# One-hots tile by tile and a moved spread in a four-layer graph network

**Trace summary.** How to read it: one execution, slowest core, us unless ns; L and a number is a source line. 1 busy time by engine, 2 the same in 40 slices (tenths; PEclk the granted TensorE clock), 3 DMA queues, 4 the chain that set the end, 5 groups by cost and what they waited for, 6 DMA issues and landing times. The chain is left out here.

```text
span 6705.2 us, 92997 instructions
## 1 busy us (share of the span) xinstructions
PE 5000.2 (75%) x29085; PEld 3395.7 (51%) x29088; DVE 3111.3 (46%) x7293; ACT 1698.3 (25%) x4273; POOL 2508.4 (37%) x2524
## 2 busy tenths in 40 slices
PE   3555776888887777777798999999999987334343
PEld 2334555777775676666444444444444444333333
DVE  5888996777775666666664212112111123111111
ACT  3006995444443333333102001001010012000000
POOL 0780004666654777777000000000000002777776
PEclk7658998999999999999899999999999998555555
DMA  3458997555553444444583553554545524111112
GB/s 116 155 164 276 327 327 213 144 145 145 145 133 98 123 127 122 121 122 115 192 297 113 192 194 131 195 186 137 192 151 173 195 74 173 51 51 52 51 51 56
DMA packets 460316, 1009.73 MB, mean 151 GB/s; under 512 B 66081, under 2 KB 309718, under 8 KB 449494
## 3 DMA queue, kind: packets, MB, share of 16 engines
q1 hardware_dynamic: 348454, 711.13, 31.8%
q0 software_dynamic: 111536, 293.76, 15.8%
HBM read 768.42 MB, written 236.21 MB: 150 GB/s over the span
## 5 line engine op out<-in xcount | busy, mean ns | idle before, releaser
L1863 POOL DMA_INDIRECT ring<-rows,stage x1428 | 1432.3, 1003 | 1202.0 <-ACT stage L1912 606.8
L1718 POOL DMA_INDIRECT ring<-rows,stage x808 | 797.7, 987 | 2716.5 <-ACT stage L1702 2470.5
L1365 PE MATMUL ps<-strip,trans_part 128*128 128x512 f16 (+1 forms) x8232 | 1606.3, 356 | 23.2 <-DVE trans_part L1282 23.2
L1937 PE MATMUL ps<-here,spread 128*128 x3264 | 936.7, 410 | 470.4 <-DVE ring L1895 438.7
L1365 PEld LDWEIGHTS ps<-strip,trans_part 128*128 128x128 bf16 x8232 | 756.5, 98 | 928.0 <-issue 77.2
L1769 PE MATMUL ps<-ring,mark 128*128 128x128 f32 x1616 | 414.7, 438 | 618.1 <-DMA ring<-rows,stage 616.8
L1937 PEld LDWEIGHTS ps<-here,spread 128*128 128x128 f32 x3264 | 562.8, 192 | 587.0 <-issue 542.2
L1895 DVE TENSOR_TENSOR ring<-ring,ps 128x512 f32<-128x512 f32 x816 | 560.7, 687 | 594.9 <-PE ps L1937 387.6
L1769 PEld LDWEIGHTS ps<-ring,mark 128*128 128x128 f32 x1616 | 357.1, 326 | 675.7 <-issue 675.7
L1955 PE MATMUL ps<-ring,mark 128*128 128x128 f32 x3264 | 686.6, 298 | 0.0
L1274 DVE TENSOR_TENSOR trans<-ps,be 128x512 f32<-128x512 f32 x96 | 66.4, 691 | 1186.5 <-PE ps L1355 1186.5
(11 more groups left out here) (339 smaller groups left out, 5369.7 us busy)
## 6 DMA issues: line engine op xcount, KB each, us to landing
strip<-adj SPq DMA_DIRECT2D x392, 800.0 KB, 4.3
adj<-piece SPq DMA_DIRECT2D x120, 640.0 KB, 4.0
locs<-loc_rows SPq DMA_DIRECT2D x420, 128.0 KB, 3.1
ahead<-ahead_piece SPq DMA_DIRECT2D x125, 320.0 KB, 4.1
back<-back_piece SPq DMA_DIRECT2D x125, 320.0 KB, 4.5
sheet<-ahead SPq DMA_DIRECT2D x25, 1600.0 KB, 7.7
sheet<-back SPq DMA_DIRECT2D x25, 1600.0 KB, 7.1
ring<-rows,stage POOLq DMA_INDIRECT x2236, 2.5
```

The costliest lines, as they stand in the source:

```text
L1365: last = eng.matmul(k.ps[:, b, 0:cols], part[:, (step * NW + w) % TABLES, m, t * D:(t + 1) * D], strip[:, at % RING, c0:c0 + cols], start= ...
L1718: eng.indirect_dma_start(ring[:, t, :], None, rows, bass.IndirectOffsetOnAxis(stage[:, t:t + 1], 0)).then_inc(s_full[q], 16)
L1863: eng.indirect_dma_start(ring[:, t, :], None, rows, bass.IndirectOffsetOnAxis(stage[:, t:t + 1], 0)).then_inc(s_full[q], 16)
L1937: last = eng.matmul(hid[:, j, :], spread[:, q, t * P:(t + 1) * P], here[:, bass.ds(cols[t] * 2, W2)], start=True, stop=True)
```

**Starting point.**

| what | before |
|---|---|
| median of 3 runs | 6689.49 us (6687.33 to 6699.69) |
| the profiled execution, its own time | 6706.94 us |
| its span | 6705.2 us |
| busy TensorE / VectorE / ScalarE / GpSimd | 5000.2 / 3111.3 / 1698.3 / 2508.4 us |
| gathers of both attention passes, L1863 | 1428, mean 1003 ns |
| gathers of the last stage, L1718 | 808, mean 987 ns |
| `mark` in the passes, L1885 | 408, mean 686 ns |
| `mark` in the last stage, L1729 | 202, mean 711 ns |
| `spread`, L1874 | 408, mean 522 ns |

**Reference program.**

```python
# first layer, in each of two steps
edge_feat = jnp.concatenate([h[src], h[dst]], axis=-1)
messages = _mlp2(edge_feat, msg_W1, msg_b1, msg_W2, msg_b2)
att = jax.nn.sigmoid(_mlp2(edge_feat, att_W1, att_b1, att_W2, att_b2))
aggregated = jax.ops.segment_sum(messages * att, dst, num_segments=num_nodes)
...
# last layer
xW = jnp.einsum('ni,rio->rno', x, W)
msg = xW[edge_type, src] * deg_inv[dst][:, None]
agg = jax.ops.segment_sum(msg, dst, num_segments=num_nodes)
return agg + x @ self_loop
```

**Modification.** In the attention passes the spread of the next quad moves from ahead of the one-hots to between the two sums of a quad. TensorE keeps the columns of several quads in four sets of registers, so each quad's columns are loaded once, in the body of an earlier quad, between the sums of its second and third tile; the wait for `mark` moves behind the first expand. In the second attention pass and the last stage the fp32 operation that makes four one-hots at once becomes four operations that read a bf16 copy of the numbers 0 to 127 and compare with a per-partition scalar.

```diff
 class Where:
-    def __init__(self, k, eng, table):
-        self.k, self.eng, self.table = k, eng, table
-        self.regs = [eng.alloc_register(f"where_{k.uid()}") for _ in range(2 * QUAD)]
+    def __init__(self, k, eng, table, quads=1):
+        self.eng, self.table = eng, table
+        while len(k.where_regs) < quads:
+            k.where_regs.append([eng.alloc_register(f"where_{k.uid()}") for _ in range(2 * QUAD)])
+        self.sets = k.where_regs[:quads]
...
 def last_pass(k, own, rows, loop, out):
...
+    lanes = k.sb("lanes", [P, P], BF16, own)
...
-                eng.scalar_tensor_tensor(mark[:, q, :, :], k.tile_no[:, 0:P].unsqueeze(1).to_broadcast([P, QUAD, P]), 0.0,
-                                         words[:, bass.ds(at, QUAD), D_LOC].unsqueeze(2).to_broadcast([P, QUAD, P]),
-                                         ALU.add, ALU.is_equal).then_inc(s_mark, 1)
+                for j in range(QUAD):
+                    last = eng.tensor_scalar(mark[:, q, j, :], lanes[:, :], words[:, bass.ds(at + j, 1), D_LOC], None, ALU.is_equal)
+                last.then_inc(s_mark, 1)
...
 def attention_pass(k, own, rows, here, w_att, b_att, early=None, loads=()):
...
-                    if q + 1 < NQ:
-                        spread_quad(i, q + 1, g + 1)
-                    elif not last:
-                        spread_quad(i + 1, 0, g + 1)
                     eng.wait_ge(s_done, g + 1)
-                    eng.scalar_tensor_tensor(mark[:, q, :, :], ...
+                    if early is None:
+                        for j in range(QUAD):
+                            marked = eng.tensor_scalar(mark[:, q, j, :], lanes[:, :], words[:, bass.ds(at + j, 1), D_LOC], None,
+                                                       ALU.is_equal)
+                    else:
+                        marked = eng.scalar_tensor_tensor(mark[:, q, :, :], ...
+                    marked.then_inc(s_mark, 1)
...
                             eng.scalar_tensor_tensor(ring[:, t, D:W2], ring[:, t, D:W2], 0.0, w_att[:, :], ALU.max, ALU.mult,
                                                      accum_out=dot[:, t:t + 1]).then_inc(s_dot, 1)
+                        if pair:
+                            continue
+                        if q + 1 < NQ:
+                            spread_quad(i, q + 1, g + 1)
+                        elif not last:
+                            spread_quad(i + 1, 0, g + 1)
...
-            tiles = Where(k, eng, k.where)
+            tiles = Where(k, eng, k.where, LAG + 2)
+            found = {}
...
-                    if more:
-                        ahead, _ = tiles.load(g + LAG)
-                    now, scalar = tiles.load(g)
+                    now, scalar = found[g]
                     if more:
                         eng.wait_ge(s_spread, g + (LAG + 1))
-                    eng.wait_ge(s_mark, g + 1)
                     for j in range(QUAD):
                         if more and j % 2 == 0:
-                            expand(g + LAG, (q + LAG) % NQ, j // 2, ahead)
+                            expand(g + LAG, (q + LAG) % NQ, j // 2, found[g + LAG][0])
+                        if j == 0:
+                            eng.wait_ge(s_mark, g + 1)
+                        if j == 2 and g + LAG + 1 < NT // QUAD:
+
+                            found[g + LAG + 1] = tiles.load(g + LAG + 1)
```

More of the change, by code:

```diff
@@ L66, in __init__ @@
         self.sems, self.used = {}, {}
+        self.where_regs = []
     def sb(self, name, shape, dt=F32, ctx=None):
@@ L1437 @@
 class Where:
-    def __init__(self, k, eng, table):
-        self.k, self.eng, self.table = k, eng, table
-        self.regs = [eng.alloc_register(f"where_{k.uid()}") for _ in range(2 * QUAD)]
+    def __init__(self, k, eng, table, quads=1):
[3 more added lines that the diff above has]
+        self.sets = k.where_regs[:quads]
     def load(self, quad):
-        self.eng.load(self.regs, self.table[0:1, bass.ds(quad, 1), :].rearrange("p g j -> p (g j)"))
-        col = [self.eng.snap(r, min_val=0, max_val=(NW - 1) * P) for r in self.regs[:QUAD]]
-        scalar = [self.eng.snap(r, min_val=COL, max_val=COL + 2 * NW - 2) for r in self.regs[QUAD:]]
+        regs = self.sets[quad % len(self.sets)]
+        self.eng.load(regs, self.table[0:1, bass.ds(quad, 1), :].rearrange("p g j -> p (g j)"))
+        col = [self.eng.snap(r, min_val=0, max_val=(NW - 1) * P) for r in regs[:QUAD]]
+        scalar = [self.eng.snap(r, min_val=COL, max_val=COL + 2 * NW - 2) for r in regs[QUAD:]]
         return col, scalar
@@ L1728, in quad @@
                 eng.wait_ge(s_done, i * RING + q + 1)
-                eng.scalar_tensor_tensor(mark[:, q, :, :], k.tile_no[:, 0:P].unsqueeze(1).to_broadcast([P, QUAD, P]), 0.0,
-                                         words[:, bass.ds(at, QUAD), D_LOC].unsqueeze(2).to_broadcast([P, QUAD, P]),
-                                         ALU.add, ALU.is_equal).then_inc(s_mark, 1)
+                for j in range(QUAD):
+                    last = eng.tensor_scalar(mark[:, q, j, :], lanes[:, :], words[:, bass.ds(at + j, 1), D_LOC], None, ALU.is_equal)
+                last.then_inc(s_mark, 1)
             c = Count(eng, s_dve)
+            c.step(eng.tensor_copy(lanes[:, :], k.tile_no[:, 0:P]))
             c.step(eng.tensor_scalar(k.deg[:, :], k.deg[:, :], 1.0, None, ALU.max))
@@ L1879, in body @@
                     at = i * in_body + q * QUAD
-                    if q + 1 < NQ:
-                        spread_quad(i, q + 1, g + 1)
-                    elif not last:
-                        spread_quad(i + 1, 0, g + 1)
                     eng.wait_ge(s_done, g + 1)
-                    eng.scalar_tensor_tensor(mark[:, q, :, :], k.tile_no[:, 0:P].unsqueeze(1).to_broadcast([P, QUAD, P]), 0.0,
-                                             words[:, bass.ds(at, QUAD), D_LOC].unsqueeze(2).to_broadcast([P, QUAD, P]),
-                                             ALU.add, ALU.is_equal).then_inc(s_mark, 1)
+                    if early is None:
[3 more added lines that the diff above has]
+                    else:
+                        marked = eng.scalar_tensor_tensor(mark[:, q, :, :], k.tile_no[:, 0:P].unsqueeze(1).to_broadcast([P, QUAD, P]),
+                                                          0.0, words[:, bass.ds(at, QUAD), D_LOC].unsqueeze(2).to_broadcast([P, QUAD, P]),
+                                                          ALU.add, ALU.is_equal)
+                    marked.then_inc(s_mark, 1)
                     eng.wait_ge(s_full[q], i * landed + landed)
@@ L1901, in body @@
                                                      accum_out=dot[:, t:t + 1]).then_inc(s_dot, 1)
+                        if pair:
[4 more added lines that the diff above has]
+                            spread_quad(i + 1, 0, g + 1)
             eng.memset(att[:, :, 1], 1.0).then_inc(s_set, 1)
+            eng.tensor_copy(lanes[:, :], k.tile_no[:, 0:P]).then_inc(s_set, 1)
+            eng.wait_ge(s_set, 2)
             eng.sem_inc(s_add, 1)
@@ L1967, in _ @@
                 eng.wait_ge(s_here, 16)
+            for g in range(LAG + 1):
+                found[g] = tiles.load(g)
             for g in range(LAG):
-                first, _ = tiles.load(g)
                 eng.wait_ge(s_spread, g + 1)
                 for pair in range(2):
-                    expand(g, g, pair, first)
+                    expand(g, g, pair, found[g][0])
             for i in range(bodies):
```

**Estimate beforehand.** The prediction took the VectorE-TensorE handover of one PSUM pair to bound the first pass, and GpSimd's gathers the second pass and last stage. Gains of 92 + 64 + 23 = 179 us gave 6510 us, range 6455 to 6590.

**Effect.** Run time went down by 2.6%.

The changed kernel takes 6521.35 us (median of 8 runs, 6519.73 to 6528.02) against 6693.82 us before (8 runs, 6687.33 to 6699.69). The ratio is 0.9743, 95% interval 0.9732 to 0.9754: 172 us, 2.6%, faster.

A forecast was written before the change was run, and what follows sets the result against it.

The forecast's parts named there:

- the loop between VectorE's add and TensorE's expand: First attention pass: the one PSUM pair of sums handed between VectorE and TensorE sets the limit; 92 us to gain.
- 0.45 us a quad for both moves together: First attention pass: taken off a quad of 4.55 us by moving the spread and the column loads; 92 us.
- gathers do not limit this pass: First attention pass: three gathers per quad at 0.959 us leave GpSimd idle about a third of 4.55 us.
- 4.05 was forecast: First attention pass: two rounds of 1.13 us expand plus 0.69 us add, and handovers, about 4.05 us a quad.
- each quad's first gather lengthened by the one-hot that runs when it starts: Second attention pass: first gather lasts 1.35 us, held up by VectorE; without the excess, 816 gathers give 64 us.
- a form like the spread's, which the traces do not show holding a gather: Second attention pass: single-tile one-hots take about the same VectorE time, in a form not seen holding gathers; 64 us.
- Forecast as 23 us: Last stage: gathers back to back, mean 0.987 us; 808 times 0.028 is 23 us.
- The way to a slower time: Second pass and last stage: new one-hots hold one more gather per quad by 0.4 us; about 6760 us; slower 0.04.

**Why the prediction was right, and where it was not.**

The time was forecast as 6510 us and measured as 6521.35 us, against 6693.82 before. The change eases two separate limits. In the first attention pass a quad's first expand no longer starts late behind two column loads, and VectorE makes the spread while it would wait: 90 us. In the second pass and the last stage GpSimd's gathers are no longer held for long by the 0.69 us one-hot operation: 59 and 35 us in the profiles; with the one-hots alone changed the median fell by 79 us, from 6691.76 to 6612.75 us.

**First attention pass: the loop between VectorE's add and TensorE's expand, 90 us.** The forecast took this loop, through the single PSUM pair of sums, as the limit, with 92 us to gain. That was right. Each quad's first expand began 0.64 us late because two column loads of 0.59 us each stood ahead of it in TensorE's queue, and VectorE made the spread on the path to the next add. The forecast booked 0.45 us a quad for both moves together and did not say how it divides. Moving the spread alone left the pass at 923.6 us (922.8 before): VectorE's waits of 0.31 and 0.76 us only changed places. Moving the column loads alone brought it to 850.3 us, and both to 832.9 us with the one-hots as before, 832.7 us with the whole change. The loads are the main part, and the spread is worth 18 us, but only once they are out of the way. That gathers do not limit this pass was right too: with the column loads moved alone its gathers took 645 us in sum, 58 us more than before, and the pass was 72.5 us shorter. The quad now takes 4.10 us where 4.05 was forecast.

**Second attention pass: gathers held by VectorE, 59 us.** The forecast read GpSimd as the limit, with each quad's first gather lengthened by the one-hot that runs when it starts, and 64 us to gain. Limit, meeting and size were right. In this pass of the trace before, 168 of the 178 gathers that had a one-hot running 0.135 us after their start lasted over 1.0 us (69 us beyond 0.946 us in sum), and none of the 271 that had the add running. A meeting is not enough, though: the one-hot has to start first. Here most of them had started 0.13 or 0.14 us before the gather (154 meetings, all held). In the first pass 163 gathers met a one-hot that started 0.01 to 0.03 us after them, and none of these lasted over 1.0 us. In the last stage 69 of 195 meetings were held, and none of the 111 in which the one-hot started later than 0.04 us before the gather.

The Trainium skill, SBUF: State Buffer, section on its two separate sides, says that a VectorE operation with two inputs in SBUF, against a GpSimd operation that reads SBUF, or one in a mode that uses two ports, shares a port pair with GpSimd: the engine that starts first has the pair for its whole instruction, and the other waits. The add, whose second input lies in PSUM, is not such an operation, and the trace agrees on it and on the order. It does not show the reverse: the one-hots that started just after a gather took 0.70 us, where others took 0.68, and did not wait for the gather's 0.95 us.

The pass is still bound by gathers: 816 of 0.963 us and 0.30 us between them make 1031 us of its 1033. Of these, 97 still last over 1.0 us; 43 of them met the spread and 40 the dot products.

The step that failed is the reason given for the one-hots' gain: that they take "a form like the spread's, which the traces do not show holding a gather". The trace before does show it: 33 of 33 gathers of the first pass that met a spread lasted over 1.0 us, for instance 1.11 us. So a form like the spread's does not by itself free the gathers; what counts most is that each operation is short. With four operations of the old form and two fp32 tensors, one per tile, the kernel took 6532.52 us, 11 us more than the change; with fp32 in place of bf16 numbers 6522.00 us, the same as the change. What the new form would gain without the cut, as one operation on four tiles, no run shows. Nor are the one-hots alone in this pass: with the spread moved and the one-hots left as they were it already took 1049 in place of 1092 us, since fewer gathers started under a one-hot and those that did were held for less (93 gathers, 17 us in sum, against 178 and 69). The gains do not add up: one-hots alone 56 us, the moved spread alone 43, the whole change 59.

**Last stage: the same hold, 35 us.** Forecast as 23 us. The mechanism was right and the size was off: the forecast took 0.959 us, the mean gather of the first pass, for one that nothing holds, and that mean had held gathers in it. An unhindered gather takes 0.944 us, so 808 times (0.987 - 0.944) is 35 us. With the one-hots alone changed the stage fell from 1042.7 to 1009.0 us. Of the 35 us, about 28 come from cutting the operation into four, and about 7 from one tensor source in place of two; the split is rough, since with the old one-hots this stage took from 1036.0 to 1045.2 us in four kernels.

**The way to a slower time**, that the new one-hots hold a further gather per quad, did not come: they run longer in sum (four take 0.87 us where one took 0.69), but only 1 of the last stage's 808 gathers exceeded 1.0 us.

The three stages make 184.5 us between the two profiles, and the medians differ by 172 us; the profiled execution of before was 13 us longer than its median. What in it was longer stays open.

**What to carry to other kernels.**

Where two engines hand one buffer to and fro, write down both halves of the loop: moving work on one side into a wait gains nothing while the other side starts late, and a register load ahead of a matmul can be such a late start. Where GpSimd issues gathers back to back, look at which VectorE operation is already running when the long ones start, and cut that operation into short ones, or move it, before looking for one with less work. Changes that shift the phase of two engines overlap in what they save, so their gains should be measured alone and together.

**What the runs showed of the hardware that was not expected.**

- A load of eight registers on TensorE's queue takes 0.59 us and stands in the order of the matmuls; with two in a row ahead of it an expand came 0.70 us after the end of the add that it waits for, and 0.25 us after it once they were moved (ends of the adds 1504.38 before and 1504.58 after).
- A gather of 0.944 us grew to as much as 1.466 us under one VectorE operation of 0.69 us, and to at most 1.064 us under four of 0.29 us.
- It matters which of the two starts first, by hundredths of a microsecond. In the first pass before, a one-hot that started 0.02 us after a gather left it at 0.95 us, where one that started 0.13 us before a gather in the second pass made it 1.35 us:

```profile
1509.77 0.95 POOL L1863 DMA_INDIRECT ring<-rows,stage  x1 [1.09 <-issue]
1509.79 0.70 DVE L1885 SCALAR_TENSOR_TENSOR mark<-tile_no,by_dst 128x512 f32<-128x512 f32 x1
...
2605.20 0.67 DVE L1885 SCALAR_TENSOR_TENSOR mark<-tile_no,by_dst 128x512 f32<-128x512 f32 x1
2605.33 1.35 POOL L1863 DMA_INDIRECT ring<-rows,stage  x1 [0.30 <-issue]
```

- Short one-source operations hardly hold gathers: in the last stage, of 196 gathers that met one-hots made tile by tile, 1 lasted over 1.0 us with one tensor source, and 63 with two. In the second pass of the changed kernel, where other operations run close by, it was 20 of 145.
- Longer one-source VectorE operations do hold them: in the second pass of the changed kernel 43 of 109 gathers that met the spread lasted over 1.0 us, as here in its timeline:

```profile
2505.20 0.48 DVE L1881 TENSOR_SCALAR spread<-locs,lane 128x512 f32<-128x512 bf16 x1
2505.43 1.07 POOL L1870 DMA_INDIRECT ring<-rows,stage  x1 [0.30 <-issue]
```
